# Layer 1's first attention pair prepared between the experts, and the activations' halves subtracted on GpSimd

## The diff under test

From the second chunk on (n = 16) GpSimd subtracts the activations' halves. Pair 0's preparation and the first batch's values are handed out among the experts n = 42 to 121, with scores in banks 6 and 7; the biases come earlier, in another order, and the shares' transposes move into `wt`. The clears that stood behind the experts move to GpSimd between its subtractions, together with its last subtraction of x. ScalarE's Silu of the gate moves behind the 12th exponential of pair 0. The pair loop begins at k = 0, and only the first product with the values waits for the last sum. `add_positions`, `rest`, `maxima1`, `project`, `scores1` and `turn_maxima1` compute what they did.

```diff
-        share_t = [q2[0][:].bitcast(F32)[:, b * P:(b + 1) * P] for b in range(B)]
+        share_t = [wt[:, (T + 4 + b) * P:(T + 5 + b) * P] for b in range(B)]
+        BIAS_AT = {5: 0, 9: 1, 25: 2, 41: 3, 45: 4, 49: 5, 53: 6, 57: 7}
+        VALUES_AT = {42 + 2 * t: t for t in range(T)}
+        ASKED_AT = {60: (0, 0), 62: (0, 1), 64: (1, 0), 66: (1, 1)}
+        LEADING_AT = {65: (0, 0), 67: (0, 1), 69: (1, 0), 71: (1, 1)}
+        REST_AT = {67: (0, 0), 69: (0, 1), 71: (1, 0), 73: (1, 1)}
+        SCORES_AT = {76: ((0, 0), (1, 0)), 80: ((0, 1), (1, 1)), 84: ((0, 2), (1, 2)), 88: ((0, 3), (1, 3)),
+                     95: ((0, 4),), 98: ((1, 4),), 101: ((0, 5),), 104: ((1, 5),), 107: ((0, 6),), 110: ((1, 6),),
+                     113: ((0, 7),), 116: ((1, 7),)}
+        TURNED_AT = {91: 0, 119: 1}
+        ROWS_AT = {93: 0, 121: 1}
...
+            def split_middle(n):
+
+                pool.wait_ge(mid_hi_ready, n + 1)
+                pool.wait_ge(mid_lo_ready, n)
+                nc.gpsimd.tensor_tensor(mid_lo[:, n % 2], mid1[:, n % 2], mid_hi[:, n % 2], ALU.subtract).then_inc(mid_lo_ready, 1)
+
+            for i in range(2):
+                nc.gpsimd.memset(negm[i][:], 0.0)
+            nc.gpsimd.memset(ones_half, 1.0)
+            for n in range(E1, NT // 4 * E1):
+                split_middle(n)
+                if n in (20, 24):
+                    nc.gpsimd.memset(q2s[n // 4 - 5][0:D, :], 0.0)
+                if n == 30:
+                    smaller_x(3)
+                if n == 40:
+                    pool.wait_ge(share_ready, B)
+                    nc.gpsimd.memset(q2s[2][0:D, :], 0.0)
+                if n == 62:
+                    pool.wait_ge(b2_psum, NT // 4)
+                    nc.gpsimd.memset(q2s[3][0:D, :], 0.0)
+                if n == 68:
+                    pool.wait_ge(up_psum, HALF * E1 * 2)
+                    nc.gpsimd.memset(kst2[0:D, 0, :], 0.0)
+                if n == 72:
+                    nc.gpsimd.memset(kst2[0:D, 1, :], 0.0).then_inc(ones_ready, 1)
+            pool.wait_ge(up_psum, T * E1 * 2)
+            nc.gpsimd.memset(kst2[0:D, 2:4, :], 0.0).then_inc(ones_ready, 1)
             pool.wait_ge(acc_ready, NT * E1)
-            nc.gpsimd.memset(ones_half, 1.0)
-            for j in range(4):
-                last = nc.gpsimd.memset(q2s[j][0:D, :], 0.0)
-            last.then_inc(ones_ready, 1)
...
+                if n - (2 if n < HALF * 8 else 1) in BIAS_AT:
+                    bias_of(BIAS_AT[n - (2 if n < HALF * 8 else 1)])
+                if n - 1 in VALUES_AT:
+                    copy_values1(VALUES_AT[n - 1])
+                if n in LEADING_AT:
+                    leading(0, *LEADING_AT[n])
+                if n in ROWS_AT:
+                    max_rows1(0, ROWS_AT[n])
...
+            def whole_gate():
+
+                act.wait_ge(acc_ready, NT * E1)
+                nc.scalar.activation(gate1, gate1, ACT.Silu).then_inc(gate1_ready, 1)
...
+                if i == 0 and m == 0:
+                    act.wait_ge(down_psum, T * E1)
...
+                if k == 0:
+                    whole_gate()
...
             split_middle(0)
             for n in range(NT // 4 * E1):
-                if n + 1 < NT // 4 * E1:
+                if n + 1 < E1:
                     split_middle(n + 1)
                 add_expert(n)
                 if n == 2:
...
-            dve.wait_ge(acc_ready, NT * E1)
-            for i in range(2):
-                nc.vector.memset(negm[i][:], 0.0)
-            nc.vector.memset(kst2[D // 2:D, :, :], 0.0)
-            for j in range(4):
-                last = nc.vector.tensor_scalar(kst2[0:32, j, :], ident[0:32, 16 * (j % 2):16 * (j % 2) + 1].to_broadcast([32, S]),
-                                               2.0, None, ALU.mult)
-            last.then_inc(selectors_ready, 1)
...
+                if n in ASKED_AT:
+                    add_positions(0, *ASKED_AT[n])
+                if n in (74, 75):
+                    selectors(n - 74)
+                if n in REST_AT:
+                    rest(0, *REST_AT[n])
+                if n in SCORES_AT:
+                    for m, t in SCORES_AT[n]:
+                        maxima1(0, m, t)
...
+            selectors(2)
+            selectors(3)
...
-            for k in range(-4, PAIRS + 1):
+            for k in range(PAIRS + 1):
...
+                if n in VALUES_AT:
+                    project_values1(VALUES_AT[n], 7)
+                if n in ASKED_AT:
+                    project(0, *ASKED_AT[n])
+                if n in SCORES_AT:
+                    for m, t in SCORES_AT[n]:
+                        scores1(0, m, t)
+                if n in TURNED_AT:
+                    turn_maxima1(0, TURNED_AT[n])
...
-            pe.wait_ge(acc_ready, NT * E1)
...
+                elif blk == 0:
+                    pe.wait_ge(acc_ready, NT * E1)
```

More of the change, by code:

```diff
@@ L256, in gated_layers @@
         s_ps = ps[:, 0:2, :].rearrange("p a b -> p (a b)")
+        early_ps = ps[:, 6:8, :].rearrange("p a b -> p (a b)")
         W1B = S // BANK
@@ L711, in copy_shares @@
                 act.wait_ge(ct_psum, b + 1)
+                if b == 0:
+                    act.wait_ge(y_psum, SLOTS // 2)
                 nc.scalar.copy(share_t[b], turned).then_inc(ct_ready, 1)
@@ L735, in middle, with copy_values1, leading, max_rows1 @@
                 nc.scalar.copy(mid_hi[:, e % 2], mid1[:, e % 2]).then_inc(mid_hi_ready, 1)
+            def copy_values1(n):
+                b, t = n // T, n % T
+                act.wait_ge(v1_psum, n + 1)
+                if b >= 2:
+                    act.wait_ge(pv1_psum, (b - 1) * 4 * STEPS)
+                nc.scalar.copy(v1[b % 2][:, t, :], ps[:, 6 if b else 7, :]).then_inc(v1_ready, 1)
+            def leading(k, m, half):
+                j, cols = k % 2 * 2 + m, slice(half * BANK, (half + 1) * BANK)
+                act.wait_ge(qkf_ready, 4 * k + 2 * m + half + 1)
+                if k >= 2:
+                    act.wait_ge(st_psum1, 2 * (k - 1) * STEPS)
+                    act.wait_ge(qk_ready, 4 * (k - 2) + 2 * m + half + 1)
+                nc.scalar.copy(kst[D:P, j, cols], qkf[m][D:P, cols])
+                nc.scalar.copy(kst2[D:P, j, cols], qkf[m][D:P, cols])
+                nc.scalar.mul(qhis[j][0:D, cols], qkf[m][0:D, cols], SCALE)
+                nc.scalar.mul(qhis[j][D:P, cols], qkf[m][0:D, cols], SCALE).then_inc(qk_hi, 1)
+            def max_rows1(k, half):
+                act.wait_ge(mt1_psum, 2 * k + half + 1)
+                if k < 2 and half == 0:
+                    act.wait_ge(ones_ready, k + 1)
+                if k >= 2:
+                    act.wait_ge(st_psum1, 2 * (k - 1) * STEPS)
+                for m in range(2):
+                    for t in range(HALF):
+                        c0 = half * BANK + t * P
+                        last = nc.scalar.mul(q2s[k % 2 * 2 + m][0:32, c0:c0 + P], turned[32 * t:32 * t + 32, :], 0.5)
+                last.then_inc(mt1_ready, 1)
             def at_expert(n):
@@ L817, in _ @@
                     leading_weights(0, 3)
[L819 to L856, removed]
+            for n in range(NT // 4 * E1):
+                at_expert(n)
+            def whole_gate():
+                act.wait_ge(acc_ready, NT * E1)
+                nc.scalar.activation(gate1, gate1, ACT.Silu).then_inc(gate1_ready, 1)
             def exp1(k, s, m):
@@ L867, in exp1 @@
                 nc.scalar.activation(ring[s % RING][:, m, c0:BANK], ps[:, 2 + m, c0:BANK], ACT.Exp).then_inc(e_ready1, 1)
-            for k in range(-4, PAIRS + 1):
[L870 to L876, removed]
+            for k in range(PAIRS):
+                exp1(k, 0, 0)
+                exp1(k, 0, 1)
+                exp1(k, 1, 0)
+                exp1(k, 1, 1)
+                exp1(k, 2, 0)
+                if k + 1 < PAIRS:
                     leading(k + 1, 0, 0)
@@ L879, in _ @@
                     leading(k + 1, 1, 0)
[L880 to L887, removed]
-                    leading(k + 1, 1, 1)
[L889 to L896, removed]
+                exp1(k, 2, 1)
+                exp1(k, 3, 0)
+                exp1(k, 3, 1)
+                exp1(k, 4, 0)
+                exp1(k, 4, 1)
+                exp1(k, 5, 0)
+                if k + 1 < PAIRS:
+                    leading(k + 1, 1, 1)
+                exp1(k, 5, 1)
+                if k == 0:
+                    whole_gate()
+                exp1(k, 6, 0)
+                exp1(k, 6, 1)
+                exp1(k, 7, 0)
+                exp1(k, 7, 1)
+                exp1(k, 8, 0)
+                if k + 1 < PAIRS:
                     max_rows1(k + 1, 0)
[L898 to L901, removed]
+                exp1(k, 8, 1)
+                exp1(k, 9, 0)
+                exp1(k, 9, 1)
                 if k + 4 < PAIRS:
                     copy_values1(2 * k + 8)
-                if 0 <= k < PAIRS:
-                    exp1(k, 10, 0)
-                    exp1(k, 10, 1)
+                exp1(k, 10, 0)
```

(236 more changed lines are left out.)

52 lines of the change are left out of this document (5 added, 47 removed).

## What the kernel has to compute

```python
x = x + attention0(norm(x)) * silu(ffn0(norm(x)))       # layer 0
xn = norm(x)                                            # layer 1; x is 4 x 1024 x 128
qkv = xn @ Wqkv.T; q, k, v = split(qkv)                 # 8 heads of 64
q, k = q + pe, k + pe
s = softmax(causal(q @ k.T / 8)) @ v @ Wo.T
out = 0                                                 # 16 experts, 128 -> 256 -> 128
for w1e, b1e, w2e, b2e, ce in experts:                  # ce: weights of the top 4, else 0
    out = out + (gelu(xn @ w1e + b1e) @ w2e + b2e) * ce[:, None]
x = x + s * silu(out)
```

## Baseline

| what | value |
|---|---|
| median of 3 runs | 2698.71 us (2698.14 to 2699.7) |
| profiled execution, its span | 2701.26 us, 2699.5 us |
| busy share PE, DVE, ACT, POOL | 94%, 82%, 66%, 62% |

### Its profile

How to read it: one execution, slowest core, us unless ns; L and a number is a source line. 1 busy time by engine, 2 the same in 40 slices (tenths; PEclk the granted TensorE clock), 3 DMA queues, 4 the chain that set the end, 5 groups by cost and what they waited for, 6 DMA issues and landing times.

```text
span 2699.5 us, 44960 instructions
## 1 busy us (share of the span) xinstructions
PE 2528.7 (94%) x15496; PEld 1169.2 (43%) x15496; DVE 2220.9 (82%) x2599; ACT 1792.8 (66%) x3519; POOL 1665.8 (62%) x1425
## 2 busy tenths in 40 slices
PE   6899999999999999999999998999987898898987
PEld 3344334434444444444443445667762333343433
DVE  5388998898998989998989988888885778777774
ACT  5566666666666666676666656878875656666663
POOL 1288988888988888988888983000001555455455
PEclk9999999999999999999999998999996999999999
DMA  4000000000000000000000011000000000000000
GB/s 99 0 1 1 1 1 1 1 1 1 1 1 1 1 1 1 1 1 1 1 1 1 1 28 37 2 9 2 2 1 0 1 1 9 1 9 1 9 1 9
DMA packets 29350, 16.36 MB, mean 6 GB/s; under 512 B 8648, under 2 KB 28232, under 8 KB 29128
## 3 DMA queue, kind: packets, MB, share of 16 engines
q1 hardware_dynamic: 29128, 13.49, 1.9%
HBM read 11.39 MB, written 2.10 MB: 5 GB/s over the span
## 4 chain that ended last, share of the span: by engine, by line
PE 78%; DVE 11%; ACT 6%; issue 4%; POOL 0%; DMA 0%; SPq 0%; DVEq 0%; ACTq 0%; POOLq 0%
PE ps L1555 16%; PE ps L1520 8%; PE ps L1521 7%; PE ps L1497 6%; PE ps L1543 4%; PE ps L1862 4%; PE ps L1483 2%; PE ps L1656 2%; PE ps L1618 2%; PE ps L1620 2%; PE ps L1619 2%; DVE negm L1275 2%; DVE big L1025 2%; PE ps L1597 2%; PE ps L1599 2%
## 5 line engine op out<-in xcount | busy, mean ns | idle before, releaser
L444 POOL TENSOR_TENSOR att_t<-att_t,big 128x512 f32<-128x512 f32 x768 | 989.9, 1289 | 124.3 <-ACT big L662 14.2
L662 ACT ACTIVATE big<-ps 128x512 f32<-128x512 f32 x1024 | 556.1, 595 | 297.5 <-PE ps L1521 294.4
L1011 DVE TENSOR_REDUCE negm<-ps 128x16 f32<-128x1024 f32 x512 | 617.7, 1206 | 37.5 <-PE ps L1498 36.3
L1025 DVE TENSOR_TENSOR big<-big,ps 128x1024 f32<-128x1024 f32 x512 | 610.7, 1214 | 29.9 <-PE ps L1543 29.1
L1555 PE MATMUL ps<-big 128*64 128x512 f32 x2048 | 496.6, 606 | 0.0
L1520 PE MATMUL ps<-qhi,kst 128*128 128x512 f16 x1024 | 392.8, 384 | 5.6 <-ACT big L662 4.8
L1521 PE MATMUL ps<-q,kst 128*128 128x512 f16 x1024 | 390.1, 381 | 0.0
L516 POOL TENSOR_TENSOR att_t<-att_t,vbd 128x512 f32<-128x512 f32 (+1 forms) x192 | 195.7, 1048 | 152.1 <-ACT vbd L867 152.1
L1275 DVE TENSOR_REDUCE negm<-ps 128x1 f32<-128x128 f32 (+7 forms) x256 | 189.7, 753 | 82.3 <-PE ps L1825 77.9
L654 ACT ACTIVATE q<-ps 32x128 f16<-32x128 f32 x512 | 136.6, 267 | 156.4 <-PE ps L1508 151.9
L433 POOL TENSOR_TENSOR q<-big,qhi 64x512 f16<-64x512 f32 x128 | 147.5, 1152 | 148.5 <-ACT qhi L644 148.1
(11 more groups left out here) (244 smaller groups left out, 4844.3 us busy)
## 6 DMA issues: line engine op xcount, KB each, us to landing
x_sb<-in_L_attn_hidden_states SPq DMA_DIRECT2D x4, 512.0 KB, 5.1
big<-in_L_ffn_W SPq DMA_DIRECT2D x8, 256.0 KB, 2.9
big<-in_L_ffn_w SPq DMA_DIRECT2D x4, 512.0 KB, 5.9
big<-in_L_ffn_w SPq DMA_DIRECT2D x8, 256.0 KB, 6.4
out_x<-x_sb SPq DMA_DIRECT2D x4, 512.0 KB, 3.2
big<-in_L_attn_Wqkv SPq DMA_DIRECT2D x1, 768.0 KB, 8.0
big<-in_L_attn_w_q SPq DMA_DIRECT2D x1, 512.0 KB, 5.4
big<-in_L_attn_w_o SPq DMA_DIRECT2D x1, 512.0 KB, 7.3
```

The source lines that it names most:

```text
L444: last = nc.gpsimd.tensor_tensor(w, e[:, 0] if u == 1 else w, e[:, u], ALU.add)
L662: nc.scalar.activation(weights_of(h)[:, u, :], ps[:, 2 + u % 2, :], ACT.Exp).then_inc(e_ready, 1)
L1011: nc.vector.tensor_reduce(negm[h % 2][:, t, 0:16], s_ps.rearrange("p (u c r) -> p c u r", u=U, c=NCH), mybir.AxisListType.XY, ALU.max, neg ...
L1025: nc.vector.tensor_tensor(e, e, ps[:, 5, :].unsqueeze(1).to_broadcast([P, 2, BANK]), ALU.mult).then_inc(p_ready, 1)
```

## Timing with the edit

| kernel | median, us | span of the profiled execution | clock |
|---|---|---|---|
| before, beside the changed one | 2699.2 (2698.14 to 2700.85) | 2699.5 | 0.981 |
| changed | 2671.96 (2671.23 to 2674.29) | 2672.5 | 0.987 |

The ratio is 0.99, with a 95% interval of 0.9883 to 0.9917: faster by 27 us.

What follows compares the result with a forecast made beforehand. TensorE was taken to bound the experts, with GpSimd fitting almost without slack. Gap -55, handover +2, TensorE work +17, other engines +12, attention +5, clock -3 gave -22 us: 2677 us, range 2660 to 2693.

Steps and rivals of the forecast that it cites:

- The main cause: Between the experts' last sum and the attention's first turned scores: moving preparation between the experts removes the 55.1 us gap.
- TensorE's moved work: Among the experts: twelve f32 products cost 12 us and the scores 5 us, together 17 us paid on TensorE.
- GpSimd's speed: In the experts: a 2.33 us subtraction makes a 5.1 us buffer round per second expert, fitting TensorE's 5.3 to 5.5.
- The feared way: Later 112 experts: GpSimd takes about 3 us, a 5.8 us round sets the pace, some 28 us more, ending at 2710.
- ScalarE's 19 us: Among the experts: ScalarE's copies, casts and rows, about 19 us, counted in full in the 2710 us case.
- Losses on ScalarE and GpSimd: Among the experts: GpSimd's clears and further subtraction (about 8 us) and ScalarE's blocks (about 19) cost 12 us in all.
- The handover: From the experts' end to the attention: a handover and a table load, about 2 us, remain of the gap.
- The attention: Silu and two table loads among pair 0's exponentials cost about 5 us; the clock staying up around the gap returns 3.
- the terms of 5 and 3 us: In the attention: about 5 us lost to Silu and two table loads, 3 us returned by the clock staying up.
- The row of GpSimd that the forecast used: Profile row giving 2.33 us for a subtraction on GpSimd, against 1.22 us on VectorE at the same shape.

## Review

### Why the prediction was right

The time, 2671.96 us, lies within the forecast of 2660 to 2693 us, 5 us below the likeliest value. The mechanism held; several terms were off by some microseconds each, and some of these misses cancelled each other.

- **The main cause.** A turned score is one that the exponentials read. Before the change, the attention's first turned score started 55.1 us after the experts' last sum, through values, queries, scores and maxima that waited for each other. The forecast was that this preparation leaves the gap and is paid again among the experts, where TensorE sets the pace. It was so: the start is now 1.3 us ahead of that end, and the experts end 30.8 us later. With the interleaving alone, and all subtractions left on VectorE, the kernel took 2669.01 us beside 2701.44 of the kernel before, 32.4 us less. With the move of the activations' subtractions, and of GpSimd's last subtraction of x, alone it took 2707.34, 5.9 us more. So the gain is the emptied gap, and GpSimd's part takes some of it away. Of the 55.1 us, 4.4 passed ahead of TensorE's first product, which waited for GpSimd's clears; no run parts the moved clears and the later Silu from the rest of the preparation.
- **TensorE's moved work**, forecast as 17 us, came to about 15.3. An f32 product of 512 columns cost 0.85 us, not 1.02: experts 40 to 60 hold eight more products and three more biases than before and took 9.4 us more, 9.4 / 11 = 0.85. The forecast had taken the busy time of a product's two pieces, from the start of the first to the end of the second. They start 0.43 us apart and last 0.59 each, so the 1.02 hold a tail of 0.17 beside which the next product already runs. The twelve products are 10.3 us, and the scores and turns between experts 76 and 120 about 5.0, as forecast.
- **GpSimd's speed.** The forecast took 2.33 us for a subtraction and a round of 5.1 us, which leaves almost no slack. It took 2.15 us in the stage, TensorE waited 2.7 us for it in experts 76 to 127, and the pace in experts without extra work stayed at 10.5 us for four, 2.63 each. (The forecast's 2.77 per expert was the average of a window with biases and a stop for the routing shares in it.) The feared way, GpSimd at about 3 us as the pace-maker, did not occur. Its time of 2710 us was not what its own terms give: 2699 - 22 + 28 is 2705, and with ScalarE's 19 us in place of the 12 it is 2712.
- **Losses on ScalarE and GpSimd**, forecast as 12 us, came to about 15.5. Experts 16 to 40 lost 5.7 us, and the kernel with GpSimd's part alone lost 5.6 there, the one with the interleaving alone 1.0. Of the 5.7, 1.0 are experts 20 to 24, where the engines had caught up at 2.24 us per expert before and GpSimd's subtraction with its wait (2.13 + 0.50 us) now holds them back; 2.7 are experts 31 to 33, around GpSimd's last subtraction of x (2.0 us); and 1.9 are experts 34 to 36, where VectorE's routing shares took 10.3 us beside GpSimd, against 5.5 without. TensorE's clock has a part in it that was not taken apart: from 1745 to 1772 us it was granted at 0.81, against 0.94 before and with the interleaving alone. The slower catching up and the collision are missing in the forecast. Experts 60 to 76 lost 5.8 us beyond TensorE's 2.6 by four blocks of 2.5 us of casts on ScalarE: with all subtractions on VectorE they lost 5.6 just the same, and with the casts handed out one operation per expert 3.3 came back. The two blocks of row copies, at experts 93 and 121, lost 3.2 (four experts took 12.2 us there in place of 10.5), and 0.9 lie behind expert 124, where the last subtraction takes longer.
- **The handover** was forecast as 2 us and came to -1.3, since the first scores of the attention need no sum of the experts. The step failed by counting a wait that only the products with the values have. The table load of 1.28 us is still there, between that first score and the first exponential, where it also stood before.
- **The attention** was forecast as 5 us of Silu and table loads less 3 for the clock. It came to -1.4. The first exponential follows the first turned score after 2.0 us, before after 3.7, because the row copies of the second half no longer stand between them; from that exponential to the end it is 629.0 us against 628.6. The starts of the exponentials part the two terms. Up to the 12th the changed kernel gains 0.7 us (15.9 us behind the first, against 16.6), in a stretch where the clock stood at half until 2075.6 us before, 4.7 us of it, and is now full. Silu and its two loads (6.2 us on ScalarE, 2060.02 to 2066.23) set the 13th back by 2.7 us, and 1.4 of them are left from the 17th on. So the terms of 5 and 3 us measured about 1.4 and 0.7, and the 1.7 us ahead of the first exponential stood in no term.

In sum: -56.4 + 15.3 + 15.5 - 1.4 = -27, where the forecast had -53 + 17 + 12 + 2 = -22. The losses were 3.5 us larger than forecast, and the gap, TensorE's work and the attention together 8.5 us better.

### What to carry to other kernels

A serial preparation between two busy stages is worth its full length less the bottleneck engine's share of it, and less what its blocks cost on the other engines: here 55 us of waiting held 15 us of TensorE work, and some 15 us more were lost on ScalarE and GpSimd. Whether a helper move that comes with such a change pays is a separate question, and needs a run without it: here it brought nothing and cost 5 to 7 us, as the relieved engine had room even at 90%. Work that is handed out on the second-busiest engine belongs in small pieces, as ScalarE, with 2.3 us of work in every 2.6, could give back a block of 2.5 us only over several experts, and the next block came after two.

### What the runs showed of the hardware

In these traces VectorE's operations that read two tiles in SBUF, the cores' working memory, wait until GpSimd's current subtraction has ended. Products of 128x128 took 1.85 and 1.87 us instead of 0.29, and pair 0's remainders of 64x512 (the lesser halves of its queries and keys) took up to 2.97 us in place of 0.69, one after another. VectorE's timeline of the changed kernel, and the same remainders in the kernel where VectorE keeps all subtractions (two instructions, 684 ns each in the mean):

```profile
1871.26 2.19 DVE L1273 TENSOR_TENSOR kst<-hcur,kst 64x512 f16<-64x512 f32 x1
1873.46 2.96 DVE L1274 SCALAR_TENSOR_TENSOR q<-hcur,qhi 64x512 f16<-64x512 f32 x1
```

```profile
L1272 DVE SCALAR_TENSOR_TENSOR q<-hcur,qhi 64x512 f16<-64x512 f32 x2 | 1.4, 684 | 0.0
```

The Trainium skill, "SBUF — State Buffer", section "SBUF: two separate sides", describes VectorE and GpSimd as sharing one pair of ports, an exclusive lock held for a whole instruction, which a VectorE operation with two SBUF inputs has to get too. The traces agree: the caught products end 0.15 us after GpSimd's instruction (1756.10 and 1755.95), and with each of GpSimd's subtractions issued as two of half the length they took 0.89 to 1.13 us. Operations with one operand in PSUM, TensorE's output memory, as the experts' weighted sums, kept 344 ns beside it. Reductions (0.29 us) and MAX8 did too. The row of 1873.46 waited for a subtraction that began 0.29 us after it (1873.75 to 1875.87), while GpSimd was ending a clear; why that one came first stays open.

The row of GpSimd that the forecast used seems to have held such waits already: in the kernel before, seven subtractions of the weights took 2.33 us in the mean and up to 3.06, while VectorE ran subtractions and products of two SBUF tiles beside them, and one of the same shape 2.12. No run tested that.

A row's duration holds this wait for the other engine, and the chain of waits names no line for it. It shows only when the same operation is compared between two kernels.
